# Attention with a recurrent gate on eight cores: key and query loads on ScalarE's queue, a last stage by halves, and a new order of the first projections

### What is the reference?

```python
xn = layernorm(x)                                  # x: 4 x 1024 x 1024, float32
q, k, v = xn @ wq.T, xn @ wk.T, xn @ wv.T          # 32 query heads, 8 key/value heads, width 32
s = softmax(causal(rope(q) @ rope(k).T / sqrt(32))) @ v @ wo.T

thought = layer_norm(xn, in_gamma, in_beta)[:, -1] @ agg_w + agg_b     # one row
for _ in range(4):
    t = gelu(layer_norm(thought, pn_gamma, pn_beta) @ d1_w + d1_b)     # 1024 -> 4096
    thought = thought + t @ d2_w + d2_b                                # 4096 -> 1024
broadcast = thought @ bc_w + bc_b
out = xn + sigmoid(xn @ gate_w + gate_b) * broadcast
x = x + s * silu(layer_norm(out, out_gamma, out_beta))
```

### What does the change do?

1. Queries and keys of groups 3 to 7 are loaded by ScalarE, right behind its first exponential of group g for group g + 2, where SyncE loaded them before.
2. The first projections: the high half of the key weights is made in slot 0 (was 1), its low half in four pieces on GpSimd; the value weights are loaded behind two chain blocks (were behind nine), once the key weights are split; the masks are loaded behind x tile 4, and the value `four` that is made of them is waited for only by ScalarE's first evacuation of the chain.
3. The last stage: the output projection's chunks use both halves of a PSUM bank in turn; columns 0 to 511 of s are copied once as a half, columns 512 to 1023 are read by VectorE from PSUM; the four tiles come in successive slots; each half of a tile has a store of its own. The gamma row is loaded as one row and spread by two matmuls into the banks `cp` and `tp`.
4. A new list `AT_HALF`.

```diff
-PREP, STORE = {1: W_K, SLOTS.index(("x", NJ - 2)): W_K + 1}, {}
+PREP, STORE = {0: W_K, SLOTS.index(("k", 1, 0, 0)): W_K + 1}, {}
 AT_HALF = [
-    1, 9, 11, 11, 12, 12, 16, 16, 19, 19, 21, 23, 29, 29, 29, 35, 36, 49, 52, 52, 54, 55, 57, 57, 58, 59, 59,
...
+    1, 7, 15, 24, 29, 29, 32, 32, 32, 32, 32, 43, 44, 46, 46, 48, 50, 53, 60, 60, 62, 64, 64, 64, 64, 64, 64,
...
-_z = [max(_bc + 1, SLOTS.index(("o", 1, 1))) + 2 * i for i in range(NQ)]
+_z = [max(_bc + 1, SLOTS.index(("o", 1, 0))) + i for i in range(NQ)]
-N_AT = {s + 3: i for i, s in enumerate(_z)}
-SILU_AT = {s + 4: i for i, s in enumerate(_z)}
-MOST_AT = {max(s + 1, SLOTS.index(("o", 2, i)) + 2): i for s, i in SILU_AT.items()}
-REST_AT = {max(s + 1, SLOTS.index(("o", 3, i)) + 1): i for s, i in MOST_AT.items()}
-MOST = D - CW
+N_AT = {s + 2: i for i, s in enumerate(_z)}
+SILU_AT = {s + 3: i for i, s in enumerate(_z)}
+FIRST_AT = {s + 1: i for s, i in SILU_AT.items()}
+SECOND_AT = {max(s, SLOTS.index(("o", 3, i)) + 1): i for s, i in FIRST_AT.items()}
+HALF = D // 2
...
@@ SyncE @@
             load_w(W_K)
-            sp.dma_start(picks[:], pick).then_inc(mask_in, 16)
-            sp.dma_start(mask_f[:], masks).then_inc(mask_in, 16)
             for t in range(4):
                 sp.wait_ge(tr_done, 2 * t + 2)
                 load_x(t + 4)
-                if t == 1:
+                if t == 0:
+                    sp.dma_start(picks[:], pick).then_inc(mask_in, 16)
+                    sp.dma_start(mask_f[:], masks).then_inc(mask_in, 16)
+                elif t == 1:
                     sp.dma_start(cs, rope).then_inc(cs_in, 16)
             for k in range(PLACES - 2):
+                if k == 2:
+                    wait_low(sp, W_K)
+                    load_w(W_K + 1)
                 load_block(k)
...
-                    else:
+                    elif g > KV - 3:
                         sp.wait_ge(st_done, NST * g)
-                    if 0 < g < KV - 2:
-                        load_k(g + 2)
-                        load_q(g + 2)
...
-                    sp.dma_start(outg, out_g.partition_broadcast(P)).then_inc(vec_in, 16)
+                    sp.dma_start(g_row[0:1, :], out_g).then_inc(bc_in, 16)
...
-                if s in REST_AT:
-                    i = REST_AT[s]
-                    sp.wait_ge(a_done, i + 1)
-                    sp.dma_start(out[i * P:(i + 1) * P, :], gate[:, i, :]).then_inc(out_done, 16)
+                if s in SECOND_AT:
+                    i = SECOND_AT[s]
+                    for sem_, cols_ in ((f_done, slice(0, HALF)), (a_done, slice(HALF, D))):
+                        sp.wait_ge(sem_, i + 1)
+                        sp.dma_start(out[i * P:(i + 1) * P, cols_], gate[:, i, cols_]).then_inc(out_done, 16)
@@ GpSimd @@
-                if PREP.get(s) == W_K:
+                if s < 2:
                     pool.wait_ge(w1_done, 1)
-                    one, two = halves(W_K)
-                    nc.gpsimd.tensor_tensor(two, raw_of(W_K), f32(one), ALU.subtract).then_inc(wk2_done, 1)
+                    for n in range(2 * s, 2 * s + 2):
+                        one, two, whole = (v[:, 2 * n:2 * n + 2] for v in (*halves(W_K), raw_of(W_K)))
+                        nc.gpsimd.tensor_tensor(two, whole, f32(one), ALU.subtract).then_inc(wk2_done, 1)
@@ ScalarE @@
                         act.wait_ge(ring_used, n + 1)
+                        if n < PARTS:
+                            act.wait_ge(four_done, 1)
...
-            act.wait_ge(four_done, 1)
             for s, slot in enumerate(SLOTS):
...
                     chain(s, 0)
+                    if u == 0 and 0 < g < KV - 2:
+                        load_k(act, g + 2)
+                        load_q(act, g + 2)
...
-                if kind == "o7" or (kind == "o" and slot[1]):
-                    for c, i in ([(0, i) for i in range(NQ)] if kind == "o7" else [slot[1:]]):
-                        act.wait_ge(o_done, c * NQ + i + 1)
-                        nc.scalar.activation(s_sb[i][:, c * CW:(c + 1) * CW], pb[i][:, 0:CW], ACT.Copy
-                                             ).then_inc(s_done, 1)
+                if kind == "o" and slot[1] == 1:
+                    i = slot[2]
+                    act.wait_ge(o_done, NQ + i + 1)
+                    nc.scalar.activation(s_sb[i][:, 0:HALF], pb[i][:], ACT.Copy).then_inc(s_done, 1)
@@ VectorE @@
-            dve.wait_ge(mask_in, 32)
-            nc.vector.tensor_tensor(four[:], ...).then_inc(four_done, 1)
...
+                    elif t == 3:
+                        dve.wait_ge(mask_in, 32)
+                        nc.vector.tensor_tensor(four[:], ...).then_inc(four_done, 1)
...
-                    link(nc.vector.scalar_tensor_tensor(A, A, minus_mean[:, i:i + 1], outg, ALU.add, ALU.mult))
+                    dve.wait_ge(g_plane_done, 2)
+                    for n, plane in enumerate((cp, tp)):
+                        part = A[:, n * 512:(n + 1) * 512]
+                        last = nc.vector.scalar_tensor_tensor(part, part, minus_mean[:, i:i + 1], plane[:], ALU.add, ALU.mult)
+                    link(last)
...
-                if s in MOST_AT:
-                    with_s(MOST_AT[s], slice(0, MOST), D // CW - 2)
-                if s in REST_AT:
-                    i = REST_AT[s]
-                    with_s(i, slice(MOST, D), D // CW - 1)
-                    dve.sem_inc(a_done, 1)
+                if s in FIRST_AT:
+                    i = FIRST_AT[s]
+                    A = gate[:, i, 0:HALF]
+                    dve.wait_ge(s_done, i + 1)
+                    dve.wait_ge(silu_done, i + 1)
+                    link(nc.vector.tensor_tensor(A, A, s_sb[i][:, 0:HALF], ALU.mult))
+                    nc.vector.tensor_tensor(A, A, xs[i][:, 0:HALF], ALU.add).then_inc(f_done, 1)
+                if s in SECOND_AT:
+                    i = SECOND_AT[s]
+                    A = gate[:, i, HALF:D]
+                    dve.wait_ge(silu_done, i + 1)
+                    dve.wait_ge(o_done, NQ * (D // CW - 1) + i + 1)
+                    link(nc.vector.tensor_tensor(A, A, pb[i][:], ALU.mult))
+                    nc.vector.tensor_tensor(A, A, xs[i][:, HALF:D], ALU.add).then_inc(a_done, 1)
@@ TensorE @@
+                        if n == 1:
+                            pe.wait_ge(tp_free, len(TP))
+                            for m, plane in enumerate((cp, tp)):
+                                nc.tensor.matmul(plane[:], picks[0:1, 0:P], g_row[0:1, m * 512:(m + 1) * 512], ...)
...
-                            pe.wait_ge(s_done, (c - 1) * NQ + i + 1)
+                            if c > 1:
+                                pe.wait_ge(s_done, i + 1)
...
+                        bank = pb[i][:, c % 2 * CW:(c % 2 + 1) * CW]
```

More of the change, by code:

```diff
@@ L339, in build_kernel @@
         ks = [at(f"ks{i}", v, [P, T], F32R)[0:QR + 1, :] for i, v in enumerate((K_AT, KS1_AT, KS2_AT))]
-        bc_row, outg, outb = (at(n, v, [P, D])[:] for n, v in (("bc_row", BC_AT), ("outg", BC_AT + D), ("outb", KS1_AT + T)))
+        bc_row, g_row, outb = (at(n, v, [P, D])[:] for n, v in (("bc_row", BC_AT), ("g_row", BC_AT + D), ("outb", KS1_AT + T)))
         acc = at("acc", BC_AT, [P, REP, OWN])[:]
@@ L407, in build_kernel @@
         xs_in = [sem(f"xs_in{i}") for i in range(NQ)]
-        o_done, s_done = sem("o_done"), sem("s_copied")
+        o_done, s_done, g_plane_done = sem("o_done"), sem("s_copied"), sem("gamma_spread")
+        f_done = sem("first_half")
         zmean_done, zsq_done, zvar_done, er_done, z_done, silu_done, a_done = (
@@ L441, in wait_low @@
             if w == W_K:
-                engine.wait_ge(wk2_done, 1)
+                engine.wait_ge(wk2_done, 4)
             else:
@@ L447, in piece, with load_q, load_k @@
             return pr[:, PIECE_AT[j]:PIECE_AT[j] + REP * PIECE_W[j]].rearrange("p (h t) -> p h t", h=REP)
+        def load_q(engine, g):
+            for p0, part in ((0, 0), (2 * HD, 1)):
+                engine.dma_start(f32(qs[g % 3][p0:p0 + HD]), q_d[g // 2, part]
+                                 .rearrange("e (f g) t -> (e f) g t", g=2 * REP)
+                                 [:, (g % 2) * REP:(g % 2 + 1) * REP, :]).then_inc(q_in[g % 3], 16)
+        def load_k(engine, g):
+            engine.dma_start(f32(ks[g % 3][0:2 * HD]), k_d.rearrange("r e (f g) t -> (r e f) g t", g=KV)
+                             [:, g, :]).then_inc(k_in[g % 3], 16)
         @block.sync
@@ L466, in x_own @@
                 return x[SHARE * i * P:(SHARE * i + 1) * P, :]
[L468 to L476, removed]
             load_x(0)
@@ L502, in _ @@
                     load_block(PLACES - 1)
-                if s - 1 in PREP and PREP[s - 1] + 1 < NCHUNK and PREP[s - 1] + 1 not in (W_O, W_O + 1, W_O + 2):
+                if s - 1 in PREP and W_K < PREP[s - 1] < NCHUNK - 1 and PREP[s - 1] + 1 not in (W_O, W_O + 1, W_O + 2):
                     wait_low(sp, PREP[s - 1])
@@ L513, in _ @@
                         spare_back(sp, 2)
-                        load_k(1)
```

(61 more changed lines are left out.)

### What does the profiler show before the change?

How to read it: one execution, slowest core, us unless ns; L and a number is a source line. 1 busy time by engine, 2 the same in 40 slices (tenths; PEclk the granted TensorE clock), 3 DMA queues, 4 the chain that set the end, 5 groups by cost and what they waited for, 6 DMA issues and landing times.

```text
span 578.6 us, 9026 instructions; the slowest of 8 cores (563.3 to 578.6 us)
## 1 busy us (share of the span) xinstructions
PE 512.9 (89%) x3541; PEld 299.8 (52%) x3541; DVE 263.6 (46%) x566; ACT 228.5 (39%) x353; POOL 196.9 (34%) x134
## 2 busy tenths in 40 slices
PE   3279899999949899989979999999899999999990
PEld 2255679655536868763332434343343433286990
DVE  3732530143425435014546666556455631333497
ACT  2623122130241011136525556655446575554541
POOL 3420110010111000011726657664728586940130
PEclk9979799999969899999979999999899999989996
DMA  8799995799998992968986459779959899995103
GB/s 237 242 315 341 343 325 182 225 318 340 289 328 250 282 295 83 340 187 255 307 248 216 131 193 368 223 231 319 374 148 344 297 296 336 339 371 219 41 0 145
DMA packets 25707, 149.36 MB, mean 258 GB/s; under 512 B 3393, under 2 KB 3777, under 8 KB 9794
## 3 DMA queue, kind: packets, MB, share of 16 engines
q1 hardware_dynamic: 25266, 148.21, 77.7%
q10 hardware_dynamic: 400, 0.59, 0.7%
HBM read 140.33 MB, written 8.39 MB: 257 GB/s over the span
## 4 chain that ended last, share of the span: by engine, by line
PE 58%; DMA 22%; DVE 8%; ACT 5%; issue 3%; SPq 1%; POOL 1%; ACTq 0%; DVEq 0%
PE pb L1080 19%; PE cp L1174 14%; DMA raw<-in_main_w 8%; PE pb L1138 7%; PE pa L1094 7%; PE pb L1105 6%; DMA kept<-in_chain_w 5%; DMA q_scratch<-r 4%; DMA mask_f<-in_masks 2%; ACT qs L792 2%; PE pb L1119 1%; DVE hl L876 1%; PE tp L1191 1%; DMA gate<-in_gate_b 1%; ACT hl L709 1%
## 5 line engine op out<-in xcount | busy, mean ns | idle before, releaser
L785 ACT ACTIVATE pr<-pb 128x512 f32<-128x512 f32 (+1 forms) x160 | 85.2, 554 | 107.6 <-PE pb L1138 54.1
L615 POOL TENSOR_TENSOR acc<-acc,pr 128x1536 f32<-128x1536 f32 (+5 forms) x48 | 102.2, 2130 | 10.6 <-ACT pr L785 6.5
L1080 PE MATMUL pb<-xt,hl 128*128 128x512 f32 x288 | 81.0, 435 | 6.3 <-POOL hl L680 5.6
L1094 PE MATMUL pa<-ks,qs 96*128 96x512 f32 (+1 forms) x192 | 71.3, 410 | 15.2 <-ACT ks L794 10.3
L1080 PEld LDWEIGHTS pb<-xt,hl 128*128 128x128 f32 x288 | 58.5, 210 | 32.7 <-issue 14.5
L1080 PEld LDWEIGHTS pb<-hl,xt 128*128 128x128 f32 x576 | 72.0, 195 | 6.4 <-issue 6.0
L1080 PE MATMUL pb<-hl,xt 128*128 128x256 f32 x576 | 74.2, 288 | 0.0
L1138 PE MATMUL pb<-qs,ks 97*128 97x512 f32 (+1 forms) x160 | 68.3, 442 | 4.1 <-DMA qs<-mt 3.4
L1138 PEld LDWEIGHTS pb<-qs,ks 97*128 97x128 f32 x160 | 30.4, 193 | 59.0 <-ACT pr L785 31.6
L909 DVE CUSTOM_DVE_ANT_0 junk<-pa,mask_q 128x256 bf16<-128x256 f32 (+1 forms) x64 | 33.4, 555 | 59.7 <-PE pa L1094 50.6
L664 POOL TENSOR_TENSOR r<-rt,r 128x1024 fp32r<-128x1024 f32 x6 | 14.3, 2385 | 127.7 <-ACT r L763 127.7
(11 more groups left out here) (133 smaller groups left out, 511.8 us busy)
## 6 DMA issues: line engine op xcount, KB each, us to landing
kept<-in_chain_w SPq DMA_DIRECT2D x50, 1024.0 KB, 9.7
ring<-in_chain_w SPq DMA_DIRECT2D x48, 1024.0 KB, 11.9
raw<-in_main_w SPq DMA_DIRECT2D x10, 1024.0 KB, 12.2
kept<-in_x SPq DMA_DIRECT2D x8, 512.0 KB, 6.0
q_scratch<-r SPq DMA_DIRECT2D x8, 512.0 KB, 11.6
qs<-q_scratch SPq DMA_DIRECT2D x16, 256.0 KB, 9.1
late<-in_chain_w SPq DMA_DIRECT2D x4, 1024.0 KB, 10.7
raw_o<-in_main_w SPq DMA_DIRECT2D x4, 1024.0 KB, 12.5
```

The costliest lines, as they stand in the source:

```text
L615: nc.gpsimd.tensor_tensor(acc[:, :, SUB * j:OWN], acc[:, :, SUB * j:OWN], piece(j), ALU.add).then_inc(add_done, 1)
L785: nc.scalar.activation(piece(j)[:, :, c0:c0 + w], st[n % len(st)][:, 0:REP * w] .rearrange("p (h t) -> p h t", h=REP), ACT.Exp, scale=SCAL ...
L1080: last = nc.tensor.matmul(bank, lhs[a](k), rhs[c](k), start=(k, a, c) == (0, 0, 0), stop=(k, a, c) == (KT - 1, 1, 0))
L1094: last = nc.tensor.matmul(pa[k % 2][:, m * w:(m + 1) * w], qs[g % 3][0:QR, h, i * P:(i + 1) * P], ks[g % 3][0:QR, k0:k0 + w], start=True, ...
```

### How long did it take before?

| what | value |
|---|---|
| median of 3 runs | 591.6 us (580.98 to 596.54) |
| profiled execution, its own time | 580.41 us |
| its span, slowest core (core 5) | 578.6 us |
| spans of the eight cores | 563.3 to 578.6 us |
| mean granted TensorE clock, by core | 0.954 to 0.974 |
| busy: TensorE, VectorE, ScalarE, GpSimd | 512.9, 263.6, 228.5, 196.9 us |
| HBM traffic | 148.7 MB, 257 GB/s over the span |

### What happened to the run time?

Run time went down by 1.2%.

The changed kernel takes 572.4 us (median of 17 runs) where the kernel before took 579.6 us (17 runs beside them): the ratio is 0.9881, with a 95% interval of 0.9857 to 0.9905, so 6.9 us less. Forecast were 12.4 us less, 568.0 against 580.4.

The account below looks back on a forecast made before the run. TensorE was taken to bound the kernel, busy 512.9 of 578.6 us, with winnable idle mostly at the ends. 580.4 - 8.5 (end) - 6 (start) = 566, plus 2 for returning waits gives 568 us; range 559 to 582.

Parts of the forecast that it names:

- The last stage: Kernel's end: packing four tiles into successive slots, one slot earlier, brings the end near 570 us, saving 8 to 9 us.
- some 2 us behind the last product: Last stage: VectorE's four tiles (31 us) and two weight halves (4.6 us) end near 568 us, after the last product.
- The start: Kernel's beginning: ScalarE's 5.13 us mask wait and the key product's 5.60 us weight wait go; 6 us counted, not 10.7.
- TensorE is nearly full from 60 us on: After the start: the stated reason for counting 6 us of the start's 10.7 us.
- Chain blocks then come later than their bursts: Strongest way against: near-saturated transfers eat the start's gain, ScalarE's issues delay exponentials, giving 584 us; slower overall 0.05.
- The middle: Waits for doubled keys total 10.3 us, 7.3 group 0's; moving groups 3 to 7 wins 1 us, burst places may return it.
- 1 us for the queue: Middle: moving the loads of groups 3 to 7 off their queue is worth 1 us.
- the 2 us set aside: Middle: 2 us added to the forecast time for waits that come back, 566 to 568 us.
- over 2% faster: Whole kernel: outcome given chance 0.62, against 0.33 for within 2% and 0.05 for slower.

Follow-up runs that it names:

- three pairs of profiles: Old against new start and list: kernel before, changed; last stage alone, all else; last stage with early broadcast, changed again. First scores 249.1/243.8, 251.5/242.4, 252.0/245.9 us.

### Why was the prediction right in direction and half wrong in size?

**The main cause.** The gain of 6.9 us (ratio 0.9881, 0.9857 to 0.9905) comes for the most part from the last stage. With the last stage alone, and the chain's broadcast half a slot earlier, the kernel before ran at 0.9921, 4.6 us less, beside 0.9898 for the whole change on the same chip. With everything but the last stage it ran at 1.0003. The time from TensorE's last product to the end fell from 13.3 us to 4.2 (4.1 when run again), because the four tiles are normalised in successive slots while the product still runs, and only two half passes of VectorE (0.69 us each) and a store of half a tile are left.

**The last stage, forecast at 8 to 9 us.** The mechanism and the tail were right: 9.2 us came off. What failed is that the step counted nothing on TensorE's side. Spreading the gamma row takes four matmuls, 2.2 us in the trace, ahead of a product in which TensorE has no idle time; and at the broadcast and spread the granted clock falls to half, 1.2 GHz, and stays there longer than it did before (7.2 us against 0.8, mean of the cores). On core 4 the first 20 us from the broadcast on were granted 0.74 and held 89 matmuls; with the gamma row brought by a transfer instead, 1.00 and 142 matmuls. From broadcast to last product that kernel took 39.8 us instead of 44.2. The whole ran at 0.982 (0.9771 to 0.9869) of the kernel before, instead of 0.9881 and 0.9898; the intervals overlap, so the 4.4 us rest on the stretch more than on the total. So the stage took 9.2 us off the tail and gave about 4.4 back. The forecast had VectorE end some 2 us behind the last product, held up by its own passes. It ends 1.5 us behind, having waited 1.46 us for the product, but only with the broadcast half a slot earlier: with the old place VectorE was the one behind, and the tail was 7.0 us.

**The start, forecast at 6 us.** This is the step that failed. ScalarE's evacuation came 4.1 us earlier, and its wait for the masks was gone. The wait ahead of the first key product did not go: it went from 5.60 to 4.00 us and is now for VectorE. TensorE's idle time in the first 60 us fell by 8.8 us, more than the 6 that were counted. None of it that could be measured reached the end: with everything but the last stage the ratio was 1.0003 (0.9963 to 1.0042). The prediction reasoned that TensorE is nearly full from 60 us on, and so whatever is won before it is kept. It was lost in two places.

Ahead of the first score, waits for transfers took a part. The transfers were 88 to 92 per cent busy from 60 to 150 us in the kernel before; the changed kernel asks for work sooner and finds them full (0.98 to 1.01). The first keys come to their use over a chain of store, load and doubling. The store of a query pair took 14 us from issue to landing instead of 11.6, and the wait for group 0's doubled keys rose from 5.8 to 8.8 us to 8.3 to 11.9 us. With half of each early chain block left out of the loads, that wait fell to 3.1 to 4.7 us in the changed kernel, and its first score came 13.4 us ahead of that of the kernel before thinned in the same way; without the thinning it is 5.3 to 9.1 us ahead in three pairs of profiles. So waits ahead of the first score took back 1 to 4 us of the start's 8.8 to 9.9 us, and the thinned kernels show transfers behind them. "Chain blocks then come later than their bursts" stood in the prediction as its strongest way to the other side; it was seen (waits of 2.6 to 4.4 us at about 210 us and 1.6 to 4.6 us at about 250 us, new or larger on all cores), and so was the outcome that only the end is won, though without the losses that would have made 584 us.

The rest, 4.2 to 7.7 us in the three pairs, was lost between the first score and the broadcast, where the DMA share is no higher than before (0.84 and 0.85, against 0.86). That is told with the middle below; its cause is open.

The Trainium skill says in its page "TensorE: Matmul & The Clock Gate", section "What's actually happening", that the clock depends on how busy TensorE has been recently. The clock's fall at the wait for group 0's keys agrees: on all eight cores the changed kernel was granted 0.50 (1.2 GHz) for 10 to 14 us from about 145 us on. The fall at the broadcast, told in the last section, came with TensorE busy.

**The middle, forecast at 1 us for the queue and 2 us lost.** The 1 us for the queue never entered the sum. From the first score to the broadcast, all kernels with the new places of the chain's bursts took 275.7 to 278.4 us, all with the old ones 270.7 to 271.9 (means of the cores). The new list also leaves 1.6 us less product ahead of the broadcast. So the 2 us set aside were too few: 4 to 8 us went there. Up to 2 of them are idle time, and the rest fits a lower granted clock, 0.96 to 0.97 against 0.98. The largest piece of that lies between 280 and 300 us, where the changed kernel stood at the lower level for 12 us (mean of the cores) and the kernel before for 6. That the places did it is argued and not shown: five kernels stand against four, but the list was never changed alone, and it always came with the new start. It isn't the queue: with the loads back on SyncE the stretch took 275.7 us. It isn't the early transfers either: with half of each early chain block left out of the loads it took 276.7 us against 271.7. Whether the queue brings anything stays open. With the loads back on SyncE the ratio was 0.9941 (0.9911 to 0.9971). This lies clear of the first 0.9881 (0.9857 to 0.9905) and overlaps with the second 0.9898 (0.9862 to 0.9933), and no wait in the traces is longer without it. The Trainium skill, page "DMA: Bandwidth & Descriptors", section "Issuing engines are not separate DMA queues", says that transfers started by different engines share the same 16 DMA engines and that a second issuer saves only issuing time. The trace agrees in that the DMA share in the scores did not rise (0.86 before, 0.84 changed). The moved query loads did land sooner (7.0 us from issue to landing, where all took 9.1 before), but those left on SyncE took 10.0.

**The sum.** Forecast: 8.5 + 6 - 2, 12.4 us with rounding; 6.9 came. The measured time lies inside the stated 559 to 582 us because that range is wide: of the two gains summed, one did not reach the end and half of the other was given back. The outcome held most likely, over 2% faster, did not come. Measured: 9.2 off the tail and 4.4 back on TensorE leave 4.8 us, which the last stage alone with its place bears out (4.6). The start, the places and the queue together add what is left to the whole, 1.4 us on the same chip, and that is not clear of the intervals.

### What carries over to other kernels?

Time won ahead of a full TensorE is not kept because TensorE is full. Read the DMA share of the stretches behind the gain too, and follow the gain from milestone to milestone: here 5 to 9 us reached the first score and nothing that could be measured the end. Where the tail is made of passes of another engine, packing them behind the running product pays nearly whole, but price what is added to TensorE in the same place, in matmuls and in the clock behind them. And check which event starts the packed stage: half a slot was worth 3 us of tail here (0.9956 without it, 0.9921 with it, with overlapping intervals).

### What did the runs show of the hardware that was not expected?

The granted clock fell to 1.2 GHz although TensorE was busy: on the core below, the last gap ahead of the fall was 0.41 us and ended at 524.65 us. Right around the fall stood the broadcast and gamma matmuls, which the trace counts as twelve: eight with a single row of weights, four with 128. From the broadcast to the last product, five of eight cores of the changed kernel, run again, ran 10.2 us at the lower level and two 3.4 us; with the gamma row brought by a transfer, five cores ran 3.4 us there and three none. Core 4 of the changed kernel, run again, timeline:

```profile
528.38 1.12 PE L1210 MATMUL pa<-bc_row,picks 1*128 1x512 f32 x2
529.43 1.70 PE L1212 MATMUL pa<-fsb,picks 128*128 128x512 f32 x2
531.05 2.07 PE L1217 MATMUL cp<-g_row,picks 1*128 1x512 f32 x2
532.92 1.91 PE L1217 MATMUL tp<-g_row,picks 1*128 1x512 f32 x2
534.76 35.46 PE L1092 MATMUL pb<-hl_o,yt 128*128 128x256 f32 x274
```

The clock falls in the last pair of the broadcast: a pair goes from 1.12 us to 1.70 and then to about 2.0, with no idle time between them. So on this core the fall begins before the first gamma matmul. The kernel before has the same broadcast matmuls without the four behind them, and there the fall came on two of eight cores and lasted 3.4 us. What the four matmuls go with is more time at the lower level, 7.2 us against 2.1 (mean of the cores) between the two kernels that differ by them alone. At half the clock that is some 2.5 us, an estimate from these two numbers, beside the 2.2 us that the matmuls take. So a few matmuls of one row can cost about as much behind them as they take themselves.
